# The order of the halves in a 16-head attention: which heads' transposed scores are computed beside which heads' scores

## The chip, the cores and the metric

The kernel runs on one core of a Trainium2 chip. The metric is the device time of one execution in microseconds (us), from launch to end. TensorE is PE in the profile, VectorE is DVE, ScalarE is ACT, GpSimd is POOL, SyncE is SP.

## The reference

The program is a decoder of four layers on `x`, 16 sequences of 128 tokens of width 256, in float32. Each layer has a token mixer, a cross-attention and a feed-forward part, each added to its input and normalised. Four of these twelve parts are attention with 16 heads of width 16:

```python
q = split_heads(x @ Wq)            # 16 heads x 16
k, v = split_heads(c @ Wk), split_heads(c @ Wv)   # c: ctx_1024, or x itself in L3_attn
s = (q @ k^T) / sqrt(16)
p = softmax(s, over the keys)      # L2: a mask; L3_attn: a factor for each pair of tokens
x = layernorm(x + (p @ v) @ Wo)    # L3_attn: no Wo
```

They are the cross-attention of layer 1 (with a rotation of q and k), the cross-attention of layer 2 (with a mask), the self-attention of layer 3 (with a penalty factor) and the cross-attention of layer 3.

## The kernel before, in words

All four are built by one function, `attention16`, and are called stage x1, x2, a3 and x3 here. In the trace the tiles of x1, x2 and x3 all begin with `x_`, those of a3 with `a_`; they are told apart by time: x1 from 799 to 990 us, x2 from 1699 to 1860, a3 from 2160 to 2335, x3 from 2350 to 2485.

**Turns.** Each engine walks the same list of turns written out by hand, `for n in TURNS`. In turn n the kernel computes scores of batch n, transposed scores and exponentials of batch n-1, sums over values of batch n-1 (n-2 in a3), and output, residual and normalisation of older batches. Engines are kept in step by semaphores; `since(eng, event, b)` is a wait until the event has happened for batch b.

**Two kinds of scores.** `score` (L2042) computes queries by keys into the PSUM tile `pR`; DVE takes the maximum over the keys from it (`maximum`, L2252), TensorE turns the maxima (`maxima`, L2105), and DVE writes them into spare rows of the query tile (`put_maxima`, L2259). `shifted_score` (L2047) then computes keys by queries, already less the maximum, into `pT`; ACT takes the exponentials from it (`exponentials`, L2167, or L2165 in a3) into `Pr`, and these are the moving operand of the sums over values (`columns`, L2073).

**Where a head lies.** A matmul of either kind takes a pair of heads: 32 rows (partitions) of `qx` and `kx`. So the 128 rows are four groups of 32: group 0 and 1 are "half 0", group 2 and 3 are "half 1". Both operands of a matmul are read from its row group, and it uses only these 32 rows of the array. `pR[:, j, ...]` and `pT[:, j, ...]` are one PSUM bank for each j, four banks in all, and both halves pass through the same four banks, one after the other.

**The loop that the change touches** is `scores(n, half)`. For half 0 and later for half 1, it issues eight `score` of batch n on this half's rows, and interleaved with them eight `shifted_score` of batch n-1 on the other half's rows:

```python
for c in range(SLOTS16):            # 4
    for j in range(NH):             # 2
        if live(n):
            done = score(half, j, c, n)
        if live(n - 1):
            last = shifted_score(1 - half, j, c, n - 1)
```

In the trace each of these float32 matmuls is two LDWEIGHTS and two MATMUL records, so a call has 16 MATMUL of L2042 and 16 of L2047. Batches run from 0 to 15: in turn 0 only scores exist, in turn 16 only transposed scores, and in turns 1 to 15 both. That makes 15 turns x 2 calls x 4 stages = 120 calls with both.

**What stands around it.** PE, in turn n: wait for `qx` and `kx` of batch n (`q_stored`, `k_stored`) and for the maxima of batch n-1 (`m_stored`); `scores(n, 0)`; projections, a transposition back, or output, by the stage; wait until DVE has taken the first maxima out of `pR` (`mx_ready[0]`) and ACT the first exponentials out of `pT` (`e_done`); `scores(n, 1)`; more projections or output; `maxima`; the sums over values. DVE, in turn n: `maximum(n, 0)`, in x1 the rotation of q (L2275), `normalise` (L2301, L2304), `maximum(n, 1)`, in x1 the rotation of k, `residual` (L2282, L2285; in a3 it comes right after `maximum(n, 0)`), `put_maxima`, and in a3 `weigh` twice (L2265). ACT: the exponentials of the half that the first call made, query copies, the exponentials of the other half, key copies (L2200, L2197).

Of the kernel before, what the change touches and what calls it, by code (L numbers as in the profile page):

```python
# [1838 lines left out]
def attention16(core, a, name, early, bq=False, bv=False, bo=False, own=False, rope=False, mask=None, penalty=None,  # L1839
# [3 lines left out]
    with Stage(core, name) as s:  # L1843
# [61 lines left out]
        t_ready = [s.sem(f"t_ready{i}") for i in range(2)]  # L1905
# [14 lines left out]
        def live(b):  # L1920

            return 0 <= b < NB

        def since(eng, event, b):

            if b >= 0:
                eng.wait_ge(event, b + 1)
# [66 lines left out]
        def _(pe):  # L1994
# [55 lines left out]
            def scores(n, half):  # L2050

                if mask is not None:
                    if live(n):
                        masks(pR, mask[0], n)
                    if live(n - 1):
                        masks(pT, mask[1], n - 1)
                for c in range(SLOTS16):
                    for j in range(NH):
                        if live(n):
                            done = score(half, j, c, n)  # L2060
                        if live(n - 1):
                            last = shifted_score(1 - half, j, c, n - 1)
                if live(n):
                    done.then_inc(s_ready[half], 1)
                if live(n - 1):
                    last.then_inc(t_ready[1 - half], 1)

            def columns(part, lhs, b):
                for t in range(KD):
# [45 lines left out]
            for n in TURNS:  # L2115
                if live(n):
                    since(pe, q_stored, n)
                    since(pe, k_stored, n)
                    since(pe, mx_ready[1], n - 1)
                if live(n - 1):  # L2120
                    since(pe, m_stored, n - 1)
                    since(pe, e_done[0], n - 2)
                scores(n, 0)
                if rope and live(n + 1):
                    projections(n + 1)
                if live(n - LAG - 3):
                    turn_back(n - LAG - 3)
                if own and live(n - LAG - 2):
                    output(n - LAG - 2, n)
                if kv and live(n + 1):  # L2130
                    projections(n + 1)
                if live(n):
                    since(pe, mx_ready[0], n)
                if live(n - 1):
                    since(pe, e_done[1], n - 1)
                scores(n, 1)
                if own and live(n + 1):
                    projections(n + 1)
                if rope and live(n + 1):
                    turned_keys(n + 1)  # L2140
                if not own and live(n - LAG - 2):
                    output(n - LAG - 2, n + 1)
                if not kv and live(n):
                    maxima(n)
                if live(n - LAG):
                    attend_values(n - LAG)
                if kv and live(n):
                    maxima(n)
                if live(n - LAG):
                    attend_sums(n - LAG)  # L2150

        @block.scalar
        def _(act):
            early.wait(act)
            act.wait_ge(v_cleared, len(V))
            if moved:
                act.wait_ge(biases_ready, 1)
            if penalty is not None:
                act.wait_ge(lift_ready, 1)

            def exponentials(b, half):
                since(act, t_ready[half], b)
                since(act, o_ready, b - 2)
                if penalty is not None:
                    ins = act.activation(Pr[b % 2][half][:], pT[:], ACT.Exp, bias=lift[:], scale=SCALE)  # L2165
                else:
                    ins = act.activation(Pr[b % 2][half][:], pT[:], ACT.Exp, scale=SCALE)  # L2167
                ins.then_inc(e_done[half], 1)

            def query(b):  # L2170
                since(act, q_summed if rope else q_ready, b)
                since(act, t_ready[0], b - 4)
                src = q32 if rope else pq
                for i in range(PAIR):
                    if moved:
                        for c in range(KD * i, KD * (i + 1)):
                            ins = act.activation(qx[b % 4][:, c, :], src[:, c % KD, :], ACT.Identity, bias=bqm[:, c:c + 1],
                                                 scale=own_rows[:, i:i + 1])
                    else:
                        ins = act.activation(qx[b % 4][:, KD * i:KD * (i + 1), :], src[:, 0:KD, :], ACT.Copy,  # L2180
                                             scale=own_rows[:, i:i + 1])
                ins.then_inc(q_stored, 1)

            def key(b):
                if kv:
                    src = keys_of[:, :, bass.ts(b, P)]
                elif rope:
                    since(act, k_summed, b)
                    src = k32
                else:  # L2190
                    since(act, k_ready, b)
                    src = pk
                since(act, t_ready[0], b - 4)
                for i in range(PAIR):
                    if moved:
                        for c in range(KD * i, KD * (i + 1)):
                            ins = act.activation(kx[b % 4][:, c, :], src[:, c % KD, :], ACT.Identity, bias=bkm[:, c:c + 1],  # L2197
                                                 scale=others[:, i:i + 1])
                    else:
                        ins = act.activation(kx[b % 4][:, KD * i:KD * (i + 1), :], src[:, 0:KD, :], ACT.Identity,  # L2200
                                             bias=minus[:, i:i + 1], scale=others[:, i:i + 1])
                ins.then_inc(k_stored, 1)

            def value(b):
                if kv:
                    since(act, o_ready, b - len(V))
                    act.copy(pair_halves(V[b % len(V)]), values_of[:, b, :].rearrange("p (a i d) -> p a i d", i=PAIR, d=DH)
                             ).then_inc(v_copied, 1)
                else:
                    since(act, v_ready, b)  # L2210
                    since(act, v_stored, b - 1)
                    act.copy(v32[:], pv).then_inc(v_copied, 1)

            def turn_back(b):
                since(act, xT_ready, b)
                act.copy(core.XT[:, :, bass.ts(b, P)], pX[:, 0:KD, :]).then_inc(xT_stored, 1)

            for n in TURNS:
                if live(n - 1):
                    exponentials(n - 1, 1)  # L2220
                if live(n - LAG - 3):
                    turn_back(n - LAG - 3)
                if rope and live(n + 1):
                    value(n + 1)
                if not own and live(n + 1):
                    query(n + 1)
                if live(n - 1):
                    exponentials(n - 1, 0)
                if own and live(n + 1):
                    query(n + 1)  # L2230
                    value(n + 1)
                if live(n + 1):
                    key(n + 1)
                if kv and live(n + 1):
                    value(n + 1)

        @block.vector
        def _(dve):
# [67 lines left out]
            for n in TURNS:  # L2306
                if live(n):
                    maximum(n, 0)
                if own and live(n - LAG - 2):
                    residual(n - LAG - 2)  # L2310
                if rope and live(n + 1):
                    rotate(n + 1, q_ready, bqc, bqc2, rq, q_turned, q_summed)
                if live(n - LAG - 1):
                    normalise(n - LAG - 1)
                if live(n):
                    maximum(n, 1)
                if rope and live(n + 1):
                    rotate(n + 1, k_ready, bkc, bkc2, rk, k_turned, k_summed)
                if not own and live(n - LAG - 2):
                    residual(n - LAG - 2)  # L2320
                if live(n):
                    put_maxima(n)
                if live(n - LAG - 2):
                    spread(n - LAG - 2)
                if penalty is not None and live(n - 1):
                    weigh(n - 1, 1)
                    weigh(n - 1, 0)
                if live(n - LAG - 2):
                    scaled(n - LAG - 2)

# [1886 lines left out]
```

## Time and profile before

| | |
|---|---|
| median of 3 runs | 2903.98 us (2894.84 to 2904.68) |
| the profiled execution | 2894.84 us, of which span 2892.9 us |
| PE busy | 2415.0 us (83%) |
| DVE busy | 1421.9 us (49%) |
| ACT busy | 847.3 us (29%) |
| POOL busy | 676.6 us (23%) |
| mean granted TensorE clock | 0.914 |

The span runs from the first to the last instruction of the program; the 1.9 us beside it are launch and end. The busy shares are averages over some twenty stages that follow one another; the four stages of `attention16` take 662 us of the span together.

### The profile page before, as it was taken

How to read it: one execution, taken by the hardware profiler on the slowest of the kernel's cores; microseconds unless marked ns; L12 is line 12 of the kernel's file. 1: busy time of each engine (PE TensorE's matmuls, PEld its weight loads, DVE VectorE, ACT ScalarE, POOL GpSimd, SP SyncE). 2: the span in 40 equal slices, each digit the busy share in tenths (PEclk: the TensorE clock that was granted, in tenths of full speed). 3: DMA queues.
4: the chain of work that ended last, by engine and by line, in shares of the span. 5: the costliest groups of instructions: out<-in, count | busy, mean ns of one | idle time of the engine just before them, and what ended most of it. 6: DMA issues, size and time to landing. Idle time of an engine off the chain costs nothing. (4 is left out here: it accounts for less than half of the span.)

```text
span 2892.9 us, 53588 instructions
## 1 busy us (share of the span) xinstructions
PE 2415.0 (83%) x20563; PEld 1900.2 (66%) x20565; DVE 1421.9 (49%) x2899; ACT 847.3 (29%) x1462; POOL 676.6 (23%) x1011
## 2 busy tenths in 40 slices
PE   7869999568889899899889979729887869499990
PEld 3847777334578665799778856518656657399980
DVE  3256666576458631121267747551167958611115
ACT  1123333453234311011122224302245525122220
POOL 1932222231123200122112201102212212123331
PEclk8979999888989999999999989959889979799995
DMA  9020000100020000688500020015400000289982
GB/s 339 6 78 1 0 0 1 30 0 0 1 83 2 31 1 0 254 311 322 199 16 0 0 81 2 31 45 146 129 1 2 3 4 3 90 286 325 325 278 89
DMA packets 163710, 254.27 MB, mean 88 GB/s; under 512 B 17760, under 2 KB 124512, under 8 KB 163296
## 3 DMA queue, kind: packets, MB, share of 16 engines
q1 hardware_dynamic: 154336, 230.98, 23.1%
q0 software_dynamic: 9216, 21.06, 2.7%
q8 instruction: 114, 1.87, 0.3%
q14 instruction: 44, 0.36, 0.0%
HBM read 220.35 MB, written 31.13 MB: 87 GB/s over the span
## 5 line engine op out<-in xcount | busy, mean ns | idle before, releaser
L3180 PE MATMUL te_pU<-te_xsT,te_wu 128*128 128x128 f32 x1952 | 235.6, 278 | 1.6 <-DVE te_xsT L3260 1.6
L3180 PEld LDWEIGHTS te_pU<-te_xsT,te_wu 128*128 128x128 f32 x1952 | 233.0, 195 | 5.4 <-issue 2.4
L3201 PE MATMUL te_pY<-te_wd,te_hT 128*128 128x256 f32 x976 | 220.8, 379 | 0.0
L3201 PEld LDWEIGHTS te_pY<-te_wd,te_hT 128*128 128x128 f32 x976 | 180.7, 190 | 22.0
L2252 DVE TENSOR_REDUCE x_mx<-x_pR 128x8 f32<-128x1024 f32 x96 | 117.4, 1223 | 74.5 <-PE x_pR L2042 71.5
L2167 ACT ACTIVATE x_Pr<-x_pT 128x1024 f32<-128x1024 f32 x96 | 97.9, 1020 | 169.5 <-PE x_pT L2047 169.5
L1117 PE MATMUL x_pB<-early,x_xlT 128*128 128x384 f32 x384 | 137.5, 502 | 4.7 <-DVE x_qn L1344 3.0
L2042 PE MATMUL x_pR<-x_kx,x_qx 32*128 32x128 f32 x1536 | 118.4, 293 | 22.3 <-ACT x_kx L2200 13.8
L2042 PEld LDWEIGHTS x_pR<-x_kx,x_qx 32*128 32x128 f32 x1536 | 100.3, 196 | 51.2 <-issue 45.8
L3221 ACT ACTIVATE te_hT<-te_pU 128x512 f32<-128x512 f32 x78 | 46.6, 597 | 242.4 <-PE te_pU L3180 242.4
L2047 PE MATMUL x_pT<-x_qx,x_kx 32*128 32x128 f32 x1536 | 115.6, 289 | 1.4 <-ACT x_Pr L2167 1.2
L3239 DVE COPY te_ys<-te_pY 128x256 f32<-128x256 f32 x61 | 25.9, 425 | 162.8 <-PE te_pY L3201 162.8
L3234 DVE TENSOR_TENSOR te_hT<-te_pU,te_sg 128x512 f32<-128x512 f32 x44 | 30.4, 692 | 149.4 <-ACT te_sg L3219 149.4
L1117 PEld LDWEIGHTS x_pB<-early,x_xlT 128*128 128x128 f32 x384 | 71.1, 195 | 47.8 <-issue 5.4
L3219 ACT ACTIVATE te_sg<-te_pG 128x512 f32<-128x512 f32 x44 | 26.3, 597 | 251.4 <-PE te_pG L3180 251.4
L2047 PEld LDWEIGHTS x_pT<-x_qx,x_kx 32*128 32x128 f32 x1536 | 96.9, 192 | 3.2 <-ACT x_Pr L2167 1.7
L3236 DVE COPY te_xsT<-te_pT 128x256 f32<-128x256 f32 x61 | 25.7, 421 | 134.5 <-PE te_pT L3174 134.5
L1974 POOL TENSOR_TENSOR x_rstd<-x_ve,mhalf 128x1 f32<-128x1 f32 x48 | 26.3, 549 | 277.6 <-DVE x_ve L2291 277.6
L3180 PE MATMUL te_pG<-te_xsT,te_wg 128*128 128x128 f32 x704 | 86.0, 275 | 0.0
L2301 DVE RECIPROCAL x_R<-x_pO 128x256 f32<-128x256 f32 x48 | 83.9, 1748 | 0.5 <-PE x_pO L2073 0.5
L3180 PEld LDWEIGHTS te_pG<-te_xsT,te_wg 128*128 128x128 f32 x704 | 82.5, 193 | 0.0
L2000 PE MATMUL x_pq<-XT,early 128*128 128x128 f32 x512 | 78.1, 308 | 5.2 <-PEq L284 3.0
(618 smaller groups left out, 5601.3 us busy)
## 6 DMA issues: line engine op xcount, KB each, us to landing
te_wu<-in_L_ffn_w_upT SPq DMA_DIRECT2D x39, 1024.0 KB, 5.6
te_wd<-in_L_ffn_w_downT SPq DMA_DIRECT2D x39, 1024.0 KB, 5.7
te_wu<-in_L_ffn_up SPq DMA_DIRECT2D x22, 1024.0 KB, 5.0
te_wg<-in_L_ffn_gate SPq DMA_DIRECT2D x22, 1024.0 KB, 7.0
te_wd<-in_L_ffn_down SPq DMA_DIRECT2D x22, 1024.0 KB, 7.8
moe_first<-in_L_ffn_W SPq DMA_DIRECT2D x8, 1024.0 KB, 8.6
ao_got<-ys_slots SPq DMA_DIRECT2D x12, 512.0 KB, 6.1
xs_slots<-zeros SPq DMA_DIRECT2D x1, 5120.0 KB, 23.5
```

The lines of the kernel that those rows point to most:

```text
L1117: ins = pe.matmul(pB[:, n, 0:HALF], xlT[t][:, src + k, :], w[:, k, bass.ts(n, HALF)], start=(k == 0), stop=(k == KD - 1))
L1974: pool.tensor_tensor(rstd[:], ve[:], core.mhalf[:], ALU.pow).then_inc(rstd_ready, 1)
L2000: ins = pe.matmul(out[:, t, :], ws[t // KD][:, k, bass.ts(t % KD, P)], src[:, k, bass.ts(b, P)], start=(k == 0), stop=(k == KD - 1))
L2042: return pe.matmul(pR[:, j, c, :], qx[b % 4][g, c, :], kx[b % 4][g, c, :], start=mask is None, stop=mask is None or c == SLOTS16 - 1)
L2047: return pe.matmul(pT[:, j, c, :], kx[b % 4][g, c, :], qx[b % 4][g, c, :], start=mask is None, stop=mask is None or c == SLOTS16 - 1)
L2167: ins = act.activation(Pr[b % 2][half][:], pT[:], ACT.Exp, scale=SCALE)
L2252: dve.tensor_reduce(out, pR[:].rearrange("p j (i t) n -> p (j i) t n", i=PAIR), AX.X, ALU.max).then_inc(mx_ready[half], 1)
L2301: dve.reciprocal(R[:], pO[:, 1, :, :]).then_inc(o_inverted, 1)
L3180: ins = pe.matmul(out[g][:, m, :], w[:, k, bass.ts(PER * g + m, P)], xsT[:, k, :], start=(k == 0), stop=(k == KD - 1))
L3201: ins = pe.matmul(pY[u][:, 0, :], hT[:, k, :], wd[u][:, k, :], start=(k == 0), stop=(k == KH - 1))
L3221: act.activation(hT[:, PER * g:PER * (g + 1), :], pU[g][:], act_fn).then_inc(h_done, 1)
L3234: dve.tensor_tensor(hT[:, PER * g:PER * (g + 1), :], pU[g][:], sg[g][:], ALU.mult).then_inc(h_done, 1)
```

## The change

In each call of `scores`, the transposed scores now are those of the same half as the scores, where they were those of the other half. Waits, exponentials and penalty factors follow: whatever was done for half 1 first and half 0 second is now done for half 0 first and half 1 second. The number of instructions, their sizes, the PSUM banks and the waits of each engine stay as they are; nothing is moved to another engine and no DMA is touched.

```diff
                         if live(n):
                             done = score(half, j, c, n)
                         if live(n - 1):
-                            last = shifted_score(1 - half, j, c, n - 1)
+                            last = shifted_score(half, j, c, n - 1)
                 if live(n):
                     done.then_inc(s_ready[half], 1)
                 if live(n - 1):
-                    last.then_inc(t_ready[1 - half], 1)
+                    last.then_inc(t_ready[half], 1)
...
                 if live(n - 1):
                     since(pe, m_stored, n - 1)
-                    since(pe, e_done[0], n - 2)
+                    since(pe, e_done[1], n - 2)
                 scores(n, 0)
...
                 if live(n - 1):
-                    since(pe, e_done[1], n - 1)
+                    since(pe, e_done[0], n - 1)
                 scores(n, 1)
...
             def query(b):
-                since(act, t_ready[0], b - 4)
+                since(act, t_ready[1], b - 4)
...
             def key(b):
-                since(act, t_ready[0], b - 4)
+                since(act, t_ready[1], b - 4)
...
             for n in TURNS:
                 if live(n - 1):
-                    exponentials(n - 1, 1)
+                    exponentials(n - 1, 0)
...
                 if live(n - 1):
-                    exponentials(n - 1, 0)
+                    exponentials(n - 1, 1)
...
                 if penalty is not None and live(n - 1):
+                    weigh(n - 1, 0)
                     weigh(n - 1, 1)
-                    weigh(n - 1, 0)
```

## Rows read from the trace of the kernel before

**Rows 1.** The page: instructions by line and operation, busy and mean time.

```profile
L2042 PE MATMUL x_pR<-x_kx,x_qx 32*128 32x128 f32 x1536 | 118.4, 293 | 22.3 <-ACT x_kx L2200 13.8
```

**Rows 2.** Busy time by windows: one steady turn each of x1, x2, x3, a3.

```profile
905.23:915.87 10.64, 10.29 (x173) 9.18 (x173) 8.80 (x19) 4.57 (x8) 3.77 (x7) 1.00 0.01 4
1749.64:1759.04 9.40, 9.06 (x154) 6.25 (x153) 6.83 (x12) 4.34 (x8) 1.63 (x3) 1.00 0.01 3
2423.56:2431.19 7.63, 7.17 (x144) 5.64 (x145) 6.63 (x12) 4.40 (x8) 1.63 (x3) 1.00 0.01 2
2250.60:2260.18 9.58, 8.09 (x158) 6.91 (x155) 8.82 (x14) 5.77 (x12) 2.94 (x5) 1.00 0.02 4
```

**Rows 3.** Timeline (start, length), x1: a call with both kinds, its first four matmuls and its last.

```profile
909.40 0.37 PE L2042 MATMUL x_pR<-x_kx,x_qx 32*128 32x128 f32 x1
909.40 0.37 PE L2047 MATMUL x_pT<-x_qx,x_kx 32*128 32x128 f32 x1
909.41 0.37 PE L2042 MATMUL x_pR<-x_kx,x_qx 32*128 32x128 f32 x1
909.42 0.37 PE L2047 MATMUL x_pT<-x_qx,x_kx 32*128 32x128 f32 x1
...
910.30 0.27 PE L2047 MATMUL x_pT<-x_qx,x_kx 32*128 32x128 f32 x1
```

**Rows 4.** Timeline, x1: a call of turn 0, which has scores alone.

```profile
805.45 1.16 PE L2042 MATMUL x_pR<-x_kx,x_qx 32*128 32x128 f32 x16 [3.23 <-ACT x_kx L2200]
```

**Rows 5.** Timeline, PE: 64-row scores elsewhere, and masks and sums of x2.

```profile
303.68 1.61 PE L1132 MATMUL x_pS<-x_kT,x_qT 64*128 64x128 f32 x24
1752.15 0.60 PE L2034 MATMUL x_pR<-mask_out,ident_bf 128*128 128x512 bf16 x2
1756.84 1.08 PE L2073 MATMUL x_pO<-x_Pr,ones_half 128*32 128x128 f32 x32
```

**Rows 6.** Windows: first and last of six calls below full clock.

```profile
817.35:819.40 2.05, 2.05 (x33) 1.82 (x33) 0.00 (x0) 1.20 (x1) 0.00 (x0) 0.50 0.03 8
...
2364.40:2366.40 2.00, 2.00 (x33) 1.79 (x32) 0.00 (x0) 0.84 (x2) 0.00 (x0) 0.50 0.04 8
```

**Rows 7.** Timeline, x1: DVE and PE after the second call.

```profile
910.50 2.05 PE L2000 MATMUL x_pq<-CT,early 128*128 128x128 f32 x16
911.59 1.22 DVE L2252 TENSOR_REDUCE x_mx<-x_pR 128x8 f32<-128x1024 f32 x1
912.72 1.12 DVE L2275 SCALAR_TENSOR_TENSOR x_rk<-x_pq,early 128x128 f32<-128x128 f32 x4
915.87 0.34 PE L2042 MATMUL x_pR<-x_kx,x_qx 32*128 32x128 f32 x1 [0.35 <-ACT x_kx L2200]
```

**Rows 8.** Timeline, x2: the next turn's start, the only gap on PE.

```profile
1758.08 0.59 PE L2034 MATMUL x_pR<-mask_out,ident_bf 128*128 128x512 bf16 x2 [0.16 <-issue]
```

**Rows 9.** Timeline, x3: from the maxima's transposition to the next turn.

```profile
2429.41 0.44 PE L2105 MATMUL x_pX<-ident,x_mx 128*128 128x128 f32 x2
2430.07 0.86 DVE L2259 SCALAR_TENSOR_TENSOR x_qx<-x_pX,place,x_qx 128x256 f32<-128x256 f32 x2
2431.19 0.34 PE L2042 MATMUL x_pR<-x_kx,x_qx 32*128 32x128 f32 x1 [0.33 <-DVE x_qx L2259]
```

**Rows 10.** Timeline, a3: DVE and PE around the two calls.

```profile
2253.74 0.37 PE L2042 MATMUL a_pR<-a_kx,a_qx 32*128 32x128 f32 x1 [0.48 <-DVE a_mx L2252]
2256.62 1.22 DVE L2252 TENSOR_REDUCE a_mx<-a_pR 128x8 f32<-128x1024 f32 x1
2257.94 0.41 PE L2105 MATMUL a_pX<-ident,a_mx 128*128 128x128 f32 x2 [0.18 <-issue]
2258.38 0.88 DVE L2259 SCALAR_TENSOR_TENSOR a_qx<-a_pX,place,a_qx 128x256 f32<-128x256 f32 x2 [0.55 <-PE a_pX L2105]
2260.18 0.35 PE L2042 MATMUL a_pR<-a_kx,a_qx 32*128 32x128 f32 x1
2262.05 1.22 DVE L2252 TENSOR_REDUCE a_mx<-a_pR 128x8 f32<-128x1024 f32 x1
```

## The prediction

> **What bounds the kernel now.** I read the page first, for the lines that the change reorders: 1536 MATMUL records of L2042 in the stages x1, x2 and x3, busy 118.4 us [rows 1], and as many of L2047. The mean of one is 293 ns, but 118.4 / 1536 is only 77 ns, so several are in flight at a time. The question is how many, and why.
>
> Then the windows, one steady turn of each stage [rows 2]. The reader is to see PE's busy time against the length of the turn: 10.29 of 10.64 us in x1, 9.06 of 9.40 in x2, 7.17 of 7.63 in x3 and 8.09 of 9.58 in a3. x1, x2 and x3 are bound by PE; a3 has a DVE that is busier than PE (8.82 us). All four run at full granted clock (1.00).
>
> Last the timeline of single calls. A call with both kinds (32 records) starts four matmuls within 0.02 us and its last one 0.90 us after the first [rows 3]. So 32 records take eight rounds of four, 0.90 / 8 = 0.112 us a round, and 0.90 + 0.27 = 1.17 us in all. A call of turn 0 has 16 records, scores alone, on two row groups, and takes 1.16 us [rows 4]: half the work in the same time. It goes two at a time, at the same 0.111 us a round. This is the row on which the prediction rests.
>
> **The change part by part.** Nothing is added or removed. What changes is on which rows the matmuls of a call lie. Before, the scores of half 0 use row groups 0 and 1 while the transposed ones use 2 and 3: four groups, eight records each. After, both kinds use groups 0 and 1 in the first call and 2 and 3 in the second: two groups, sixteen records each, and the other half of the array stands idle.
>
> *Price of a call.* A row group takes one record in 0.111 us, whether two groups work [rows 4] or four [rows 3]. The same pace shows where 64-row matmuls share the array in two halves: 24 records in 1.61 us, (1.61 - 0.27) / 12 = 0.112 us a pair [rows 5]. Sixteen records a group are 16 x 0.112 = 1.79 us where eight were 0.90: **+0.89 us a call** at full clock, if the queue lets both groups run side by side all the time. The bound below is 0 (the pace is not set by row groups, see the rivals). The bound above comes if matmuls start strictly in program order: the program then has four records in a row for group 0 (a score and a transposed score, two records each), then four for group 1, and so on. Only the last of one run overlaps the first of the next: 32 - 7 = 25 rounds, 2.80 us, +1.9 us a call. I take 0.89, since before the change the same kind of run, two records for a group and then two for the next, lost nothing: four groups start within 0.02 us although a second record of the first group should stand between them [rows 3], and two groups finish 16 records in eight rounds [rows 4].
>
> The Trainium skill ("TensorE: Matmul & The Clock Gate", Part 3, The mechanism) says that weight loads overlap matmuls in flight only where the row group differs, and that matmuls themselves start and end in program order. The first half is what the rows above show. Taken at its word the second half would give the 2.80 us call; the four starts within 0.02 us speak against it, unless the two records of a float32 matmul are not neighbours in the queue, which no row here shows.
>
> *How much of it sets the end, stage by stage*, for the 15 turns with both kinds:
>
> x1. PE goes from the first call straight on to its projections, so the first 0.89 counts in full. After the second call PE projects the next keys (910.50 to 912.55), DVE rotates them, POOL adds, ACT copies, and the next turn waits for that copy, with 0.35 us idle on PE [rows 7]. DVE starts the rotation at 912.72, right behind its second maximum (from 911.59), which today waits for DVE and not for the call: the call ends at 910.57, and 0.89 later is 911.46, still ahead of it. So the rotation moves from 912.72 to 912.55 + 0.89 and a hand-over of 0.03 (as from 2257.94 + 0.41 to 2258.38 [rows 10]), 913.47, by 0.75, while PE's own work moves by 0.89; the wait shrinks from 0.35 to 0.21. Turn: +0.89 + 0.75 = +1.64; 15 turns, **24.6 us**.
>
> x2. Between calls PE is never idle for another engine; the only gap is 0.16 us that no engine caused [rows 8]. What DVE and ACT do is hidden behind PE and stays so. +1.78 a turn, **26.7 us**.
>
> x3. The first call counts in full: DVE's maximum starts right after it, and the second call right after that. After the second call PE comes to the transposition of the maxima 0.89 later (2429.41). DVE's write into the query tile follows 0.66 later at 2430.07, because DVE is still at the residual; with PE late, the lag falls to the matmuls' 0.44 and the hand-over of 0.03, 0.47 (an estimate from [rows 9, 10]; no row of x3 shows it). So the next turn moves by 0.89 - 0.19 = 0.70 [rows 9]. +1.59 a turn, **23.9 us**.
>
> a3. The second call waits for DVE's first maximum (0.48 us idle), so DVE is in this loop [rows 10]. The second call's 0.89 moves projections, key copies, `maxima` and, since DVE waits 0.55 us for them, `put_maxima` and the two weighings behind it: DVE is ready for the next maximum at 2262.05 + 0.89 = 2262.94. The next first call starts at 2260.18 + 0.89 and ends at 2261.07 + 1.17 + 0.89 = 2263.13, so the maximum starts some 0.24 after DVE is ready. Of the first call's 0.89, the 0.65 by which DVE is late today is hidden. DVE's second maximum (2256.62) hides nothing more nor delays: the call ends at 2255.80. +1.13 a turn, **17.0 us**.
>
> *Clock.* Six of the 120 calls ran wholly or mostly at half clock, all in the first turns of a stage, and lasted about 2.1 us in place of 1.17 [rows 6]; a round is then 0.21 us. They cost some 0.8 us more each than counted: **4 us**, allowing for one that is hidden.
>
> *Moved waits.* On PE, ACT and DVE each wait is exchanged for its twin of the other half, at the same place in the queue and released by the call at the same place. The weighings only swap places. That costs 0: what covers it is that half 0 is now made by the first call, as half 1 was.
>
> *Sum.* 24.6 + 26.7 + 23.9 + 17.0 + 4 = 96.2 us. On the profiled execution's 2894.84 that is 2991. The median of the runs shown lies 9 us higher and would give 3000; I take **2994**.
>
> **The rivals.**
>
> A. *The pace is that of PSUM banks, not of row groups; no change.* In turn 0 only two banks are written, so the halved throughput there could be the banks'. After the change four banks are still written, and the time would stay at 2895 to 2904. Against it: mask matmuls over all 128 rows alternate between two banks and do not overlap (one alone is about 0.38, two take 0.60, a start every 0.21 us), and 32 matmuls on four column groups write one bank in 1.08 us, (1.08 - 0.27) / 31 = 0.026 us each [rows 5]. Chance 0.04, and 0.01 that something in the new order even gains over 0.5%; it would need the exponentials of half 0 to release something earlier, and I find nothing.
>
> B. *The queue does not overlap the longer runs.* Price as above: +1.9 us a call, twice the forecast's loss and more, since slack is used up: 120 x 1.9 = 228 less some 15 hidden, a time of 3080 to 3130. It decides as soon as the queue's reach is under four matmuls with their weight loads. In the old order the fourth start of a round lay six records behind the first [rows 3], so it reaches at least that far. Chance 0.10.
>
> C. *More is hidden.* If x1 and x3 hide half of the second call's growth and a3 all but the first 0.3, 40 us of the 96 go: 2940 to 2958. For it speaks only that these turns have 0.35 and 0.33 us idle; but both waits are chains that begin behind the longer call. Chance 0.05.
>
> D. *The clock falls*, as half of the array idles for longer in each call. At half clock a round costs 0.21 in place of 0.11 us [rows 6], and a stage's PE work nearly doubles; a tenth of the four stages' 662 us there would add some 50 us, a time near 3045. Against it: x1's turn 0 ran two calls on two row groups and stayed at full clock through both. Chance 0.03.
>
> **The numbers.** The forecast has the remaining 0.77, with 2970 to 3020 as its own range (the hidden shares of x1, x3 and a3 wrong by a fifth, and either base). The range of 2955 to 3030 leaves out most of B and C and all of A. A measurement of this kernel tells about 0.5% (15 us) from no change: faster 0.01, within it 0.04, slower 0.95.
>
> **What would show it.** In the changed kernel: a call with both kinds starts its last matmul 1.79 us after its first and lasts 2.06; only two start together. L2042 and L2047 together are busy some 60 to 90 us more. A steady turn takes 12.3 in x1, 11.2 in x2, 9.2 in x3 and 10.7 us in a3; PE's wait for the keys in x1 falls to about 0.2; no stage outside these four moves. A call of 1.17 us would prove A, one of 2.8 us B, and clock digits below 9 amid the stages D.

## The result: slower, and half as much again as forecast

| | before | changed |
|---|---|---|
| median | 2903.74 us (2894.84 to 2904.68, 4 runs) | 3048.19 us (3035.75 to 3054.61, 4 runs) |
| ratio, with its 95% interval | | 1.0500 (1.0455 to 1.0544) |
| span of the profiled execution | 2892.9 us | 3052.6 us |
| mean granted TensorE clock | 0.914 | 0.894 |
| PE busy | 2415.0 us | 2592.3 us |

The median rose by 144 us where 90 were forecast (2994), and the two profiled spans lie 159.7 us apart. The page of the changed kernel has the line of [rows 1], and its twin:

```profile
L2042 PE MATMUL x_pR<-x_kx,x_qx 32*128 32x128 f32 x1536 | 188.5, 305 | 18.5 <-ACT x_kx L2200 13.3
...
L2047 PE MATMUL x_pT<-x_qx,x_kx 32*128 32x128 f32 x1536 | 176.1, 281 | 1.2 <-ACT x_Pr L2167 1.2
```

As many records, each about as long, busy for 188.5 us in place of 118.4: fewer are in flight at a time. The timeline of a call in x1 shows how many, against [rows 3] (start and length in us; each row of L2042 or L2047 joins four records):

```profile
912.28 0.50 PE L2042 MATMUL x_pR<-x_kx,x_qx 32*128 32x128 f32 x4 [0.24 <-ACT x_kx L2200]
912.57 0.42 PE L2047 MATMUL x_pT<-x_qx,x_kx 32*128 32x128 f32 x4
912.80 0.49 PE L2042 MATMUL x_pR<-x_kx,x_qx 32*128 32x128 f32 x4
...
913.91 0.49 PE L2047 MATMUL x_pT<-x_qx,x_kx 32*128 32x128 f32 x4
914.33 2.05 PE L2000 MATMUL x_pq<-XT,early 128*128 128x128 f32 x16
```

Four records start every 0.22 us, that is two every 0.11: the two-at-a-time pace of [rows 4]. A call that took 1.17 us now takes between 2.13 and 2.15. And PE's wait for the keys has fallen from 0.35 to 0.24 us.

Steady turns, by windows (columns: stretch, its length, busy time of PE, PEld, DVE, ACT, POOL, each with its number of instructions, then PEclk, the granted clock as a share of full, and two columns on DMA), against [rows 2]; again x1, x2, x3, a3:

```profile
912.28:924.74 12.46, 12.22 (x173) 11.11 (x173) 8.89 (x19) 4.69 (x8) 3.78 (x7) 1.00 0.01 1
1829.89:1841.13 11.24, 10.98 (x153) 8.23 (x153) 6.85 (x12) 4.39 (x8) 1.62 (x3) 1.00 0.01 1
2570.14:2579.43 9.29, 9.03 (x144) 7.60 (x145) 6.85 (x12) 4.40 (x8) 1.63 (x3) 1.00 0.01 2
2368.01:2381.70 13.69, 12.98 (x158) 11.71 (x154) 8.91 (x14) 5.66 (x12) 2.93 (x5) 0.75 0.00 1
```

The first three are within 0.2 us of the forecast (12.3, 11.2, 9.2) and at full clock. The fourth, a3, should have been 10.7 and is 13.69, at a granted clock of 0.75. Here lies most of the miss. The same view from the first to the last score call of each stage, first before, then changed (x1, x2, a3, x3):

```profile
805.45:972.50 167.05, 156.35 (x2530) 139.19 (x2530) 126.11 (x268) 68.18 (x117) 52.41 (x82) 0.97 0.06 18
1700.00:1848.00 148.00, 137.36 (x2233) 94.97 (x2232) 97.15 (x149) 63.61 (x116) 19.56 (x36) 0.96 0.12 38
2161.00:2312.10 151.10, 122.45 (x2196) 105.61 (x2200) 122.67 (x171) 84.00 (x175) 36.57 (x49) 0.95 0.01 2
2351.10:2472.70 121.60, 109.54 (x2106) 87.28 (x2110) 93.72 (x148) 64.39 (x117) 19.60 (x36) 0.94 0.01 3
```

```profile
805.85:1005.20 199.35, 190.47 (x2525) 173.15 (x2527) 128.48 (x269) 69.79 (x117) 52.43 (x82) 0.95 0.05 15
1734.90:1916.90 182.00, 172.75 (x2229) 128.99 (x2230) 97.56 (x149) 64.22 (x116) 19.51 (x36) 0.93 0.10 31
2231.80:2442.30 210.50, 191.78 (x2196) 173.36 (x2198) 125.17 (x171) 82.93 (x175) 35.55 (x49) 0.75 0.01 2
2480.00:2630.90 150.90, 141.62 (x2105) 120.06 (x2107) 97.16 (x149) 64.38 (x117) 19.52 (x36) 0.91 0.01 2
```

The stages grow by 32, 34, 59 and 29 us, 155 of the 160. Of the 120 calls with both kinds, 25 ran at least in part at the lower clock, where six had before; 15 of them lie in a3. DVE, ACT and POOL are busy within 4 us as long as before in each. Inside one turn of a3 in the changed kernel: the first call, PE's pause, the second call, projections, sums over values:

```profile
2368.01:2370.17 2.16, 2.16 (x37) 2.04 (x34) 2.03 (x4) 0.00 (x0) 1.04 (x2) 1.00 0.00 0
2370.17:2371.46 1.29, 0.58 (x5) 0.37 (x5) 1.29 (x2) 1.26 (x2) 0.61 (x2) 1.00 0.00 0
2371.46:2374.41 2.95, 2.95 (x33) 2.73 (x33) 2.77 (x5) 0.12 (x1) 0.00 (x0) 0.69 0.00 0
2374.41:2379.82 5.41, 5.41 (x22) 4.89 (x23) 1.08 (x1) 2.78 (x7) 0.00 (x0) 0.54 0.01 3
2379.82:2381.70 1.88, 1.88 (x65) 1.69 (x64) 1.74 (x5) 1.51 (x5) 1.27 (x2) 1.00 0.00 0
```

The granted clock falls to its lower level, 1.2 GHz, in the middle of the second call and comes back before the sums; PE is at work all that time. Every second call of a3's fifteen turns with both kinds meets the low clock: the first three run at it from end to end and last 3.92 us, the other twelve meet it on their way, and last from 2.68 us in the first of them to 3.17 in the last. DVE, which bound this stage before, now waits for the transposed maxima, 4.44 us where it waited 0.55 [rows 10]:

```profile
2379.93 0.88 DVE L2259 SCALAR_TENSOR_TENSOR a_qx<-a_pX,place,a_qx 128x256 f32<-128x256 f32 x2 [4.44 <-PE a_pX L2105]
```

### The profile page after: what moved, and what is told of

It reads as the page before. It is cut to its first block and busy times, and to the rows that moved or that the text cites. A ratio compares the mean times of both kernels' runs of the same rounds, so it can differ in the third digit from the quotient of the medians.

```text
span 3052.6 us, 53590 instructions
## 1 busy us (share of the span) xinstructions
PE 2592.3 (85%) x20565; PEld 2075.3 (68%) x20565; DVE 1428.0 (47%) x2899; ACT 848.5 (28%) x1462; POOL 675.4 (22%) x1011
## 5 line engine op out<-in xcount | busy, mean ns | idle before, releaser
L2042 PE MATMUL x_pR<-x_kx,x_qx 32*128 32x128 f32 x1536 | 188.5, 305 | 18.5 <-ACT x_kx L2200 13.3
L2042 PEld LDWEIGHTS x_pR<-x_kx,x_qx 32*128 32x128 f32 x1536 | 154.6, 200 | 48.2 <-issue 43.7
L2047 PE MATMUL x_pT<-x_qx,x_kx 32*128 32x128 f32 x1536 | 176.1, 281 | 1.2 <-ACT x_Pr L2167 1.2
L2047 PEld LDWEIGHTS x_pT<-x_qx,x_kx 32*128 32x128 f32 x1536 | 151.9, 196 | 3.0 <-ACT x_Pr L2167 1.7
L2042 PE MATMUL a_pR<-a_kx,a_qx 32*128 32x128 f32 x512 | 70.8, 328 | 20.8 <-DVE a_mx L2252 14.0
```

The source lines that it names most:

```text
L2042: return pe.matmul(pR[:, j, c, :], qx[b % 4][g, c, :], kx[b % 4][g, c, :], start=mask is None, stop=mask is None or c == SLOTS16 - 1)
L2047: return pe.matmul(pT[:, j, c, :], kx[b % 4][g, c, :], qx[b % 4][g, c, :], start=mask is None, stop=mask is None or c == SLOTS16 - 1)
```

## The experiments

All ratios are to the kernel before, run on the same chip, each with its 95% interval. "The changed kernel" is the one with the new pairing in all four stages, 3048 us.

### Which stage: old pairing in a3 alone, and new pairing in a3 alone

```diff
-                            last = shifted_score(half, j, c, n - 1)
+                            last = shifted_score(abs(half - F), j, c, n - 1)
```

F is 1 (other half) in a3 and 0 elsewhere for the first kernel, the reverse for the second; the waits, exponentials and weighings take F and 1 - F accordingly.

> The changed kernel with the old pairing (other half) in a3 alone; x1, x2 and x3 keep the new one. In the profile of the changed kernel a3 grew by 59 us where 17 were forecast, and ran at half clock for about half of each turn. If the loss is local to each stage, a3's first to last score call takes about 151 us again, the other three stages keep their growth (x1 about +32, x2 +34, x3 +29 us from first to last call), and the kernel takes 3048 - 60 = about 2988 us, 1.03 of the kernel before. If stages disturb each other (a low clock that is carried on into the next stage), a3 stays longer than 151 us or x3 changes its own time by over 5 us.

> The kernel before with the new pairing (same half) in a3 alone. Local loss: a3 takes about 210 us, a turn 13.7 us, and the kernel about 2904 + 60 = 2964 us (1.02). If the low clock in a3 came from the three other stages' new order, a3 would show the forecast turn of 10.7 us and the kernel would take about 2921 us.

Measured: old pairing in a3 alone 2992.2 us (2988.2 to 2998.7), ratio 1.0322 (1.0296 to 1.0348); a3 takes 151.1 us as before the change, a turn 9.58, the other stages 194.9, 182.0 and 150.9. New pairing in a3 alone 2948.2 us (2937.8 to 2962.9), ratio 1.0154 (1.0115 to 1.0192):

```profile
2166.80:2379.60 212.80, 194.41 (x2195) 175.79 (x2197) 125.22 (x171) 83.05 (x175) 35.58 (x49) 0.73 0.01 2
```

So the loss is local to each stage. Against the kernel before on the same chip (2899.5 us), the three other stages give 93 us, where 75 were forecast without the clock term, and a3 alone 49 in place of 17; together 142 of the 144. Its low clock is there with three untouched stages around it.

### The same kernel again

> The same kernel as the one with the new pairing in a3 alone, run and profiled again. Its four times lay far apart (2937.8 to 2962.9 us), and the profiled one, the slowest, had a3 at half clock for half of each turn. If the low clock is a state that some executions fall into and others leave, the times again spread over 15 us or more, and a faster profiled one would show turns of 10.8 us in part of a3. If it is fixed by the program, every profile shows a3 at 210 us or more, and the spread comes from elsewhere.

Measured: 2952.6 us (2949.9 to 2960.4), ratio 1.0173 (1.0152 to 1.0195). Its profile, by windows: the whole of a3, a turn in its middle, a turn near its end:

```profile
2167.40:2367.70 200.30, 180.91 (x2195) 163.19 (x2197) 125.62 (x171) 82.95 (x175) 36.80 (x49) 0.79 0.01 2
...
2251.43:2265.17 13.74, 13.03 (x158) 11.74 (x155) 9.04 (x14) 5.67 (x12) 2.99 (x5) 0.75 0.01 1
...
2317.71:2328.53 10.82, 9.79 (x155) 8.82 (x155) 9.18 (x14) 5.67 (x12) 2.96 (x5) 1.00 0.01 2
```

The same program, in the same stage, has turns of 13.7 us at a clock of 0.75 and then turns of 10.82 at 1.00. The sum of waits had forecast the second figure well (10.7); what the first has more is the clock. The times spread over 10 us, not over the 15 that were expected of a state that comes and goes. In seven long turns that follow one another the second call lengthens from 3.14 to 3.61 us: the fall comes a little earlier in each. In the next turn there is no fall at all, and of the five turns from there on four take 10.82 us.

### Short runs in the queue

The changed kernel, but for each c both scores, then both transposed scores, all on this half: two records for a row group in a row in place of four.

```diff
                     for j in range(NH):
                         if live(n):
                             done = score(half, j, c, n)
+                    for j in range(NH):
                         if live(n - 1):
                             last = shifted_score(half, j, c, n - 1)
```

> The changed kernel, same pairing, but within a call for each c both scores (groups 0 and 1) and then both transposed scores (groups 0 and 1): two matmul records for a row group in a row where the change has four. The changed kernel's calls last 2.15 us and start their last matmul 1.88 after the first, where 2.06 and 1.79 were forecast. If the 0.09 us are the price of the longer runs in the queue, calls now last 2.06 us and the kernel gains up to 10 us. If they are not, calls stay at 2.15 us. In both cases the row groups are shared and the kernel stays over 3000 us; a call near 1.17 us would mean that run length and not the shared row group was the cause.

Measured: 3013.2 us (3007.4 to 3014.2), ratio 1.0391 (1.0370 to 1.0412). A call is 2.05 us. So the longer run costs up to one round, 0.08 to 0.10 us a call, at most some 11 us in 120. The loss against the kernel before fell by more, from 144 to 114 us, above all because a3 fell from 210.5 to 180.0 us. In turns 1 to 4 its second call still ran at the lower clock from end to end; its turns, from the fifth on:

```profile
2316.52:2327.19 10.67, 9.64 (x154) 8.68 (x155) 9.18 (x14) 5.67 (x12) 2.96 (x5) 1.00 0.01 2
```

The pause before the second call is still 0.71 us long, and half of the array still idles in each call, and yet the clock holds. The two together are not enough to bring it down.

### Short runs, new pairing in a3 alone

The kernel before, with the new pairing and the inner loops of the last diff in a3 alone.

> The kernel before with the new pairing in a3 alone, and there with the short runs in the queue (both scores, then both transposed ones). Against the kernel without the short runs, a call is 0.07 to 0.10 us shorter, 3 us in all. If the clock in a3 hangs on chance, the gain is about that. If the shorter call takes a3 out of the turn of 13.7 us that recurs with the clock, as in the variant with short runs in all stages, turns after the fifth take 10.7 us, the stage 180 us, and the kernel about 2930 us, 20 us under the other and with a spread of under 10 us.

Measured: 2926.5 us (2924.4 to 2927.1), ratio 1.0075 (1.0058 to 1.0092): a3 takes 181.3 us, where it took 212.8 and 200.3 with the longer runs. 0.1 us less a call, 3 us in the stage, brings the loss from 49 us to 23, and the spread of the times from 25 and 10 us to 3. The rest of the gain is the clock: from the fifth turn on a turn takes 10.67 us at 1.00.

### Filling the pause, and a placebo

In a3, the transpositions of `output` (where PE then waits for DVE) four times over; in the placebo those of `maxima`, where PE does not wait. Both on the changed kernel; each adds six matmuls that write the same data again.

```diff
-                for k in range(KD):
+                for k in range(KD if not own else 4 * KD):
...
-                        ins = pe.transpose(y[:, bass.ts(k, P)], oT[b % 2][:, k, :], core.ident[:])
+                        ins = pe.transpose(y[:, bass.ts(k % KD, P)], oT[b % 2][:, k % KD, :], core.ident[:])
```

```diff
-                for t in range(KD):
-                    ins = pe.transpose(pX[:, 2 + t, :], mx[:, t, :], core.ident[:])
+                for t in range(KD if not own else 4 * KD):
+                    ins = pe.transpose(pX[:, 2 + t % KD, :], mx[:, t % KD, :], core.ident[:])
```

> The changed kernel, with the two transpositions of output in a3 done four times over, same data to the same place, 6 matmuls and some 0.66 us more of PE work a turn at full clock, where PE waits 0.71 us for DVE's first maximum. Theory clock: a3's extra 42 us over the forecast are the price of a clock that falls once a turn because PE pauses between two calls on half of its rows; with the pause filled the clock stays up, the turn falls from 13.7 to 10.7 - 11.2 us, and the kernel gains 35 to 45 us against the changed one, to about 3005 us. Rival waits: the extra is a chain of waits through DVE and ACT that the longer call lengthens, and the clock only follows; then more PE work gains nothing and the time stays at 3048 or rises by up to 5 us.

> The changed kernel with the two transpositions of the maxima in a3 done four times over: the same 6 extra matmuls as in the filled variant, but where PE does not pause. If it was the filled pause that brought a3's clock back (turns of 10.8 us from the fifth on), this variant keeps the low clock and turns of 13.7 us or more, and takes 3048 us or more. If any change of the turn's length brings it back, since the fall recurs only in a turn of just 13.7 us, the turns after the fourth fall to 11.3 us and the kernel takes about 3030 us.

Measured: filled 3029.5 us (3023.2 to 3034.5), ratio 1.0439 (1.0410 to 1.0467); placebo 3032.9 us (3026.6 to 3041.1), ratio 1.0451 (1.0422 to 1.0481). A turn of a3, filled, and then two of the placebo:

```profile
2307.75:2318.57 10.82, 10.44 (x160) 9.48 (x161) 9.27 (x14) 5.67 (x12) 2.97 (x5) 1.00 0.01 2
```

```profile
2297.30:2308.41 11.11, 10.40 (x161) 9.48 (x161) 8.91 (x14) 5.66 (x13) 2.94 (x4) 1.00 0.01 2
...
2328.83:2341.59 12.76, 12.05 (x164) 10.88 (x160) 8.91 (x14) 5.66 (x12) 2.92 (x5) 0.87 0.00 1
```

Both have a loss of 130 us where the changed kernel has 144. Every time of the filled kernel lies below every time of the changed one (3034.51 at most against 3035.75 at least), though the intervals of the ratios overlap a little. The placebo's times and its interval overlap those of the changed kernel, so that by the times alone its gain is not shown. The profiles are clearer. Filled, a3 took 181.0 us: `output` first runs in turn 4, and from that very turn on every turn but the last takes 10.82 us at full clock. With the placebo it took 196.2 us, hardly less than the 200.3 of the changed kernel's second profile below, and five of the ten turns from the fifth to the fourteenth still lose the clock, at other places than before. So the rival of a chain of waits is out, since more work gained time, and the same work does more in the pause than beside it. The pause is not the sole cause either, since the short runs keep it and keep the clock. The filled kernel lost 9 us again in x3 (159.5 for 150.9 us), which started with more turns at half clock.

> The changed kernel with both remedies: short runs in every call, and PE's pause in a3 filled. The short runs gave 35 us and the filling 19 us. If both work on the same thing, a3's clock, they do not add: about 3010 us, as with the short runs alone. If they add, 2995 us. It stays over 2904 + 85 = 2989 us, because the shared row groups cost 0.88 us in each of 120 calls, less what a3 and the chains hide, and neither touches that.

Measured: 3009.3 us (3004.2 to 3016.5), ratio 1.0356 (1.0338 to 1.0374), a loss of 106 us where the short runs alone had 114 and adding both would give 100. That does not decide between the two readings. In the profile a3 takes 174.9 us for 180.0, and its steady turns are equal, 10.66 and 10.67. Of the 5 us, 3 come in turn 4, the first one with the added work, which is at full clock here, and the other 2 before it, where the two kernels do the same and only the clock differed.

### The same length with the whole array at work

The kernel before; in a3 each call does its 32 records twice.

```diff
-                for c in range(SLOTS16):
+                for c in [*range(SLOTS16)] * (2 if own else 1):
```

> The kernel before with the old pairing everywhere, but in a3 each call does its 32 records twice, to the same places: 64 records on four row groups, 16 rounds, 2.06 us, as long as a call on two groups, with the whole array at work. If the low clock of a3 under the new pairing comes of half of the array idling in the calls, a3 keeps the full clock here, its turns take 10.7 us and the kernel about 2900 + 17 to 20 = 2920 us. If it comes of the timing of the turn alone, whatever the array does, a3 alternates between full and half clock as with the new pairing in a3 alone, turns take up to 13.7 us, and the kernel takes 2938 to 2963 us.

Measured: 2921.1 us (2918.3 to 2923.9), ratio 1.0070 (1.0043 to 1.0096). a3 takes 176.7 us; 64 records last 2.07 us, and a turn:

```profile
2227.15:2237.89 10.74, 9.67 (x218) 8.70 (x219) 9.18 (x14) 5.67 (x12) 2.97 (x5) 1.00 0.01 2
```

Twice the matmuls in the time of two groups, at no cost beyond the length of the call: four row groups carry 64 records in the time in which two carry 32. The kernel with short runs in a3 alone has calls of the same length (2.05 us) on half of the array; its ratio of 1.0075 cannot be told from this one, and its a3 takes 181.3 us for 176.7. At this length of the call the stage takes 25 to 30 us more than before the change either way, so here the array's idle half is at most a small part of it.

### How far the queue reaches

The kernel before, old pairing, but the loops exchanged (j outside, c inside): 16 records on groups 0 and 2, then 16 on groups 1 and 3.

```diff
-                for c in range(SLOTS16):
-                    for j in range(NH):
+                for j in range(NH):
+                    for c in range(SLOTS16):
```

> The kernel before, old pairing in all stages (scores on this half, transposed scores on the other), but the two loops of a call exchanged: j outside, c inside, so that the first 16 records alternate between groups 0 and 2 (or 2 and 0), two records each, and the last 16 between groups 1 and 3. Each group still has eight records, and all four lie within the call. If a record starts whenever its row group is free, the call still takes eight rounds, 1.17 us, and nothing changes (2900 us). If the queue reaches only a few matmuls ahead, two groups work at a time, 16 rounds, calls of 2.06 us, and the kernel takes about what the variant with short runs took, 3013 us, although no two kinds share a row group. In between, the length tells the reach.

Measured: 2982.0 us (2978.4 to 2984.9), ratio 1.0287 (1.0259 to 1.0314). A call takes 1.72 us, 13 rounds, between the two cases. In 120 calls that is at most 66 of the 80 us lost. Its timeline in a3:

```profile
2281.22 0.35 PE L2042 MATMUL a_pR<-a_kx,a_qx 32*128 32x128 f32 x1 [0.50 <-DVE a_mx L2252]
2281.23 0.37 PE L2047 MATMUL a_pT<-a_qx,a_kx 32*128 32x128 f32 x1
...
2281.78 0.37 PE L2042 MATMUL a_pR<-a_kx,a_qx 32*128 32x128 f32 x1
2281.79 0.37 PE L2047 MATMUL a_pT<-a_qx,a_kx 32*128 32x128 f32 x1
```

The rows of 0.37 us mark a group's first record. Groups 1 and 3 start only 0.56 us after groups 0 and 2, when ten records have started and six stand before the 17th. So here a record whose group is free passed six others, and did not pass eight. It is not enough that each group has only eight records; the groups must also alternate closely in the queue.

### The control, and a second profile

> The kernel before with the same extra transpositions as in the filled variant, 0.66 us of PE work a turn of a3 where PE waits 0.48 us for DVE. A control: a3 runs at full clock here from its fourth turn on. 0.48 us are free, so at most 0.2 us x 15 = 3 us lost; if the extra work ends the half-clock turns at the start of a3 earlier, up to 5 us gained. Either way within 0.5% of 2900 us.

Measured (the kernel before with the filled pause): 2905.9 us, ratio 1.0011 (0.9998 to 1.0024). Within 0.5%, as expected; there was no fallen clock to save. In the profile a3 takes 156.9 us for 151.1 and a steady turn 9.95 for 9.58, so the added work costs some 5 us in the stage, more than the 3 allowed for. With the longer pause of the changed kernel (0.71 us) it is free: a turn at full clock takes 10.82 us with it and without.

> The changed kernel once more, for a second profile. In its first profile all of a3's turns from the fifth on took 13.7 us, and the second call got 0.05 us longer from turn to turn, so the fall of the clock wanders through the turn. If where the fall stands at the start is chance, the second profile has the same turns of 13.7 us but may leave them earlier, as the kernel with the new pairing in a3 alone did in its second profile, with turns of 10.8 us behind; the stage then takes 180 to 210 us, the kernel 3036 to 3055 us. Turns of x1, x2 and x3 at full clock are again 12.46, 11.24 and 9.29 us.

Measured: 3043.8 us (two runs), ratio 1.0489 (1.0427 to 1.0551). a3 takes 200.3 us, with turns of 13.70 us and, from the tenth on, mostly of 10.8:

```profile
2276.32:2290.02 13.70, 12.77 (x157) 11.49 (x153) 8.68 (x13) 5.41 (x11) 1.84 (x3) 0.75 0.01 2
...
2370.05:2380.86 10.81, 9.78 (x154) 8.81 (x155) 9.17 (x14) 5.67 (x12) 2.95 (x5) 1.00 0.01 2
```

In the last of these turns DVE waits for the first call before it takes the first maximum:

```profile
2372.12 1.23 DVE L2252 TENSOR_REDUCE a_mx<-a_pR 128x8 f32<-128x1024 f32 x1 [0.23 <-PE a_pR L2042]
```

## Why the prediction was right in its mechanism and wrong in its size

- **The price of a call.** Forecast +0.89 us, 16 rounds. Measured +0.96 to +0.98, 17 rounds, and +0.88, 16 rounds, with the shorter runs. Two row groups do what [rows 4] showed them to do. The forecast of 60 to 90 us more for L2042 and L2047 together was too small for this price even by its own figures (0.89 in 120 calls is 107): their matmuls cover 168 us of the span before and 308 after, the clock's share included. The bound of 25 rounds from a strict order (rival B) is out, and the run of four that it rested on costs one round and no more. The prediction also read from its rows how weight loads overlap; [rows 3] and [rows 4] hold matmuls alone and do not show it. The exchanged loops show that the queue's reach is a real limit, of about six records.
- **x1, x2, x3.** Forecast +1.64, +1.78 and +1.59 us a turn, measured +1.82, +1.84 and +1.66. The two calls together grew by 0.16 to 0.18 us a turn more than forecast, and x2 and x3 hid about 0.1 of it. The keys' wait in x1 fell to 0.24 (0.21 forecast). In 15 turns: 27 + 28 + 25 = 80 us, for 75.
- **a3.** Forecast +1.13 us a turn, to 10.7: with short runs a turn at full clock is 10.67, with the changed kernel's own calls 10.82. The account of what DVE hides held. In a turn at full clock the second call starts 0.28 us later after the first than before the change (0.24 forecast) and the next turn 0.95 to 0.96 later after the second (0.89), and DVE waits 0.23 us for the longer first call (0.24 forecast). In 15 turns 16 to 19 us, for 17.
- **Clock: the step that failed.** The prediction counted the six calls that ran at half clock before, let them grow, and put down 4 us. It took for granted, without a row that shows it, that a lengthened turn keeps the clock it had. Turns at full clock account for 80 + 19 = 99 of the profiled 160 us. Of the other 61, some 57 are the clock, by subtraction, in place of 4: 41 in a3 (59 less 18.6) and 16 in the other three (5, 6 and 4 us, worked out alike), mostly in their first turns. The few that remain lie between the stages and have not been traced to a cause.
- **Rival D** named the falling clock, with the array's idle half as its reason and a chance of 0.03. The effect was there, most of it in one stage, and its price of 50 us and time of 3045 came out close (57 and 3048). That is partly luck, for the idle half alone does not bring the clock down: the short runs have full clock with half of the array idle, and six useless transpositions in the pause brought the clock back. What the profiles show is a state of the stage: turns of 13.7 us follow one another with the fall at nearly the same place in each. In two profiles the stage left this state when the fall had drifted to the start of the call; with short runs, or with the pause filled, it left earlier, at other places of the fall. In every profile of a kernel whose calls in a3 are shorter by 0.1 us, or whose pause has 0.66 us more work, the turns are at full clock from the fourth or fifth on. Why the clock falls where it does was not settled, and whether the array's idle half plays a part in entering the state neither: the doubled kernel did not have turns of the same length as the failing one.
- **Rival A**, banks: two row groups wrote four banks and still went two at a time. Out. **Rival C**, more hidden: out. At full clock 0.12, 0.12, 0.28 and 0.67 us of the calls' growth a turn are hidden in x1, x2, x3 and a3, where the forecast had 0.14, 0, 0.19 and 0.65; the rival asked for about 0.45 in x1 and x3 and 1.5 in a3.

The range ended at 3030; without the clock's share the kernel would have come to 2904 + 99 = 3003.

## What to carry to other kernels

Matmuls on different row groups cost nothing beside each other only if they also stand close together in the queue. Here all four groups of 32 rows within eight records lost nothing, while sixteen records on two groups ahead of the other two lost five rounds a call. A pairing that looks symmetric in waits and sizes can halve PE's pace if it puts both partners on the same rows. Cost such a change by rounds per row group, read from a call that has only one partner. Then ask whether the longer turn still holds TensorE's clock: where PE waits for other engines in each turn, add the case that it falls once a turn as a case of its own, priced from the half-clock turns at the start of that very stage, and profile more than once, since the same program showed both in two executions.

## What was not expected of the hardware

- A queue that passes over at most about six matmul records: loops exchanged, 13 rounds for 8, 80 us in the kernel, although each row group had as few records as before.
- The clock fell in turns in which PE was busy for 12.98 of 13.69 us, with one pause of 0.71 us ahead of the call in which it fell; the granted clock of such a turn was 0.75. The same program ran part of the stage at 1.00 and turns of 10.8 us in another execution.
- Six useless matmuls a turn in a3, put into PE's pause, took 14 us off the changed kernel's loss.
